# State-space convolution as four shifted products on TensorE, step sizes first, and a written-out token mixer

### What does this kernel compute?

```python
# state-space block: DI=256, NS=64, 4 heads, convolution over 4 rows, chunks of 128 rows
z, xBC, dt = split(x @ W_in)                       # 256, 384, 4 columns
conv = conv_b + sum(xp[:, k:k+L] * conv_w[:, k] for k in range(4))   # xp: xBC behind 3 rows of zeros
xh, B, C = split(silu(conv)); dt = softplus(dt + dt_bias)
# decays exp(segsum(dt*A)), a product in each chunk, a state carried from chunk to chunk
Y = (Y_diag + Y_off + xh * D) * silu(z)
out = (rmsnorm(Y) * norm_w) @ W_out @ W_lin + b_lin

# slice mixer: 8 heads of 64, 64 slices
sw = softmax(((x @ W_x.T + b_x) @ W_slice.T + b_slice) / temperature)  # per head, 2048 x 8 x 64
st = (x @ W_fx.T + b_fx).T @ sw / (sw.sum(tokens) + 1e-5)             # 64 slice tokens
ot = hydra(st)                                                       # 64 tokens only
out = (sw @ ot) @ out_w.T + out_b
```

### Which lines change?

The four taps are multiplied into four copies of the input weights (`w_taps`, by GpSimd), and `conv_in` sums four products with rows shifted by 0 to 3; ScalarE reads the sum twice (half, and tanh of half), and `tap` is gone. The raw step sizes of all tiles come first, in one bank, and the gate tiles are made in four lots between the first convolutions. In the last graph layer the combined logit weights are made during its first segment. The mixer's loop is written out, reads `hT` and `h_all` directly with no staged copies, has three buffers for `s_exp` and `s_sw` and four logit banks, and takes in the last group's add, norm and transposes between its tiles.

```diff
 def conv_in(g, q):                                  # TensorE
-    pe.matmul(ps[0:w, conv_bank(g, q), :], win_x[:, c0:c0 + w], hT[:, bass.ts(g + 1, 512)],
-              start=True, stop=True).then_inc(S("m_conv_in"), 1)
+    at = (g + 1) * 512
+    for k in range(HALO, -1, -1):
+        early = HALO - k if g is FIRST else 0
+        mm = pe.matmul(ps[0:w, conv_bank(g, q), early:512], w_taps[:, k, c0:c0 + w],
+                       hT[:, at + k - HALO + early:at + k - HALO + 512], start=(k == HALO), stop=(k == 0),
+                       skip_group_check=True)
+    mm.then_inc(S("m_conv_in"), 1)
...
-    warm(pe, 6, 42 if g is FIRST else 26)           # in front(g)
+    warm(pe, 6, 20 if g is FIRST else 8)
...
-    for q in range(NQ):
-        conv_in(FIRST, q)
+    pe.wait_ge(S("m_taps"), 4)
+    conv_in(FIRST, 0)
+    gate_rows(0)
+    conv_in(FIRST, 1)
+    gate_rows(1)
+    conv_in(FIRST, 2)
...
     segsum(0, 0)
-    warm(pe, 6, 26)
+    gate_rows(2)
+    gate_rows(3)
     pe.wait_ge(S("m_carry"), 1)
     segsum(0, 1)
     front(FIRST)
...
-def seed(g, q):                                     # ScalarE
-    act.copy(conv_raw[0:w, q, HALO:HALO + 512], ps[0:w, bank, :]).then_inc(S("m_conv_raw"), 1)
-    act.activation(conv[0:w, q, :], ps[0:w, bank, :], ACT.Identity, bias=conv_b[0:w, q:q + 1],
-                   scale=conv_w[0:w, q, HALO:HALO + 1]).then_inc(S("m_conv_seed"), 1)
+def conv_halves(g, q):
+    act.activation(conv[0:w, q, :], ps[0:w, bank, :], ACT.Identity, bias=conv_b[0:w, q:q + 1], scale=0.5)\
+        .then_inc(S("m_conv_half"), 1)
+    act.activation(conv_tanh[0:w, q, :], ps[0:w, bank, :], ACT.Tanh, bias=conv_b[0:w, q:q + 1], scale=0.5)\
+        .then_inc(S("m_conv_tanh"), 1)
...
-def tap(g, q, k):                                   # VectorE, three for each part
-    dve.scalar_tensor_tensor(conv[0:w, q, :], conv_raw[0:w, q, k:k + 512], conv_w[0:w, q, k:k + 1],
-                             conv[0:w, q, :], ALU.mult, ALU.add).then_inc(S("m_conv_tap"), 1)
...
 segments = gat_segments(L)                          # last graph layer, TensorE
 spread_rise(*segments[0])
-warm(pe, 0, 12)
+if L == "L3":
+    slice_weights_tensor(pe)
+else:
+    warm(pe, 0, 12)
...
+if L == "L3" and k == SEG0[L] and j in (4, 7, 10):  # VectorE, between the weights of the first segment
+    slice_weights_vector(dve, (j - 4) // 3)
...
+pe.wait_ge(S("att_pos"), NG)                        # mixer, TensorE
+for i in range(3):
+    logits(i)
+pe.wait_ge(S("att_neg"), NG)
+warm(pe, 2, 26)
+for i in range(NT):
+    if i == 7:
+        norm_tensor(pe, n, NG - 1, 5)
+    if i + 3 < NT:
+        logits(i + 3)
+    on_tile(pe, "s_sw", i)
+    pe.matmul(ps[:, 4, :], h_all[:, i, :], s_sw[:, i % 3, :], start=False, stop=False,
+              skip_group_check=True).then_inc(S("s_A"), 1)
+    on_tile(pe, "s_swT", i - 2)
+    for k in range(4):
+        mm = pe.transpose(ps[:, 2 + i % 2, k * P:(k + 1) * P], s_sw[:, i % 3, k * P:(k + 1) * P], ident[:, :])
+    mm.then_inc(S("s_turned"), 1)
...
+for i in range(NT):                                 # mixer, VectorE
+    if i + 2 < NT and i:
+        centred(i + 2)
+    dve.tensor_reduce(s_sum[:, b, :], by_head(s_exp[:, i % 3, :]), AX.X, ALU.add).then_inc(S("s_summed"), 1)
+    dve.reciprocal(s_rec[:, b, :], s_sum[:, b, :]).then_inc(S("s_rec"), 1)
+    if i == 0:
+        centred(2)
+        add_rows(dve, "L3", NG - 1)
+    if i == 1:
+        add_negative(dve, "L3", NG - 1)
+    if i == 3:
+        norm_stats(dve, n, NG - 1)
+    if i == 5:
+        norm_vector(dve, n, NG - 1)
```

More of the change, by code:

```diff
@@ L278, in norm_stats, with rooted_by_pool @@
                 dve.bn_aggr(mean_var[:, i, :], stats[:, i, :]).then_inc(S("mean_var"), 1)
+        def rooted_by_pool(n, c):
+            return n == 4 or n == 7 and c == NG - 1
         def norm_pool(pool, n, c):
@@ L462, in gat_tensor, with exponential @@
                 gates(pe, 0, n + 1, NG - 1, 4 + (NG - 1) % 2)
+        def exponential(act, L, c):
+            if L == "L1":
+                return
+            act.wait_ge(S("att"), {"L0": 0, "L3": 2 * NG}[L] + c + 1)
+            act.activation(elu[:, c % 2, :, :], att[:, c % 2, :, :], ACT.Exp).then_inc(S("elu"), 1)
         def gat_scalar(act, L, n):
@@ L537, in gat_scalar, with add_rows, add_negative @@
                 hT_high(act, n + 1, NG - 1)
+        def add_rows(dve, L, c):
+            tiles = slice(4 * c, 4 * c + 4)
+            at = {"L0": 0, "L1": NG, "L3": 2 * NG}[L] + c + 1
+            dve.wait_ge(S("att"), at)
+            if L == "L1":
+                dve.tensor_tensor(x[:, tiles, :], x[:, tiles, :], att[:, c % 2, :, :], ALU.add)\
+                    .then_inc(S("x_updates"), 1)
+            else:
+                dve.scalar_tensor_tensor(x[:, tiles, :], att[:, c % 2, :, :], 0.0, x[:, tiles, :],
+                                         ALU.max, ALU.add).then_inc(S("elu_sum"), 1)
+        def add_negative(dve, L, c):
+            if L == "L1":
+                return
+            tiles = slice(4 * c, 4 * c + 4)
+            at = {"L0": 0, "L3": NG}[L] + c + 1
+            dve.wait_ge(S("elu"), at)
+            dve.wait_ge(S("elu_sum"), at)
+            dve.scalar_tensor_tensor(x[:, tiles, :], elu[:, c % 2, :, :], 1.0, x[:, tiles, :],
+                                     ALU.min, ALU.add).then_inc(S("x_updates"), 1)
         def gat_vector(dve, L, n):
@@ L972, in conv_bank @@
         def conv_bank(g, q):
-            return q if g is FIRST else 5
+            return 6 if g is FIRST and q == 1 else 5
         def mamba_groups(eng, body):
@@ L980, in mamba_tensor, with gate_rows @@
         def mamba_tensor(pe, n):
-            pe.wait_ge(S("mamba_loaded"), 16 * 10)
+            pe.wait_ge(S("mamba_loaded"), 16 * 9)
             hT_ready(pe, n)
             for k in range(2):
-                mm = pe.matmul(ps[:, 5, k * P:(k + 1) * P], wout_T[:, k, :], w_lin[:, :], start=True, stop=True)
+                mm = pe.matmul(ps[:, 7, k * P:(k + 1) * P], wout_T[:, k, :], w_lin[:, :], start=True, stop=True)
             mm.then_inc(S("m_proj"), 1)
-            pe.wait_ge(S("m_halved"), later("m_halved", 3))
             for i in range(NT):
[L989 to L993, removed]
+                mm = pe.matmul(ps[:, 4, i * NH:(i + 1) * NH], hT[:, i * P:(i + 1) * P], win_zd[:, DI:DI + NH],
+                               start=True, stop=True)
+            mm.then_inc(S("m_dt_raw"), 1)
+            def gate_rows(c):
+                for i in range(4 * c, 4 * c + 4):
+                    if i >= 4:
+                        pe.wait_ge(S("m_z_gate"), i - 3)
+                    pe.matmul(ps[:, i % 4, 0:DI], hT[:, i * P:(i + 1) * P], win_zd[:, 0:DI], start=True, stop=True)\
+                        .then_inc(S("m_zd"), 1)
             def conv_in(g, q):
@@ L1094, in mamba_scalar @@
         def mamba_scalar(act, n):
-            act.wait_ge(S("mamba_loaded"), 16 * 10)
+            act.wait_ge(S("mamba_loaded"), 16 * 9)
             act.activation(exp_A[:, :], small_in[:, 1, :], ACT.Exp).then_inc(S("m_expA"), 1)
[L1097 to L1101, removed]
             act.wait_ge(S("m_dt_abs"), 1)
@@ L1138, in rows @@
                     act.copy(xb_rows[:, i, :], ps[:, 4 + i % 2, 0:DI + NS]).then_inc(S("m_rows"), 1)
-            for q in range(NQ):
-                seed(FIRST, q)
+            act.wait_ge(S("m_halved"), later("m_halved", 2))
+            conv_halves(FIRST, 0)
+            gate_tanh(0)
+            conv_halves(FIRST, 1)
+            gate_tanh(1)
+            conv_halves(FIRST, 2)
             act.wait_ge(S("m_cum"), 1)
@@ L1145, in mamba_scalar @@
             decays(0, 0)
-            for q in range(NQ):
-                tanh(FIRST, q)
+            gate_tanh(2)
+            gate_tanh(3)
             rows(FIRST)
@@ L1168, in body @@
                     if not last and i < NQ:
-                        seed(g, i)
-                    if not last and i >= 1:
-                        tanh(g, i - 1)
+                        conv_halves(g, i)
                     if i >= 1:
@@ L1265, in mamba_vector @@
                 .then_inc(S("m_dt_abs"), 1)
+            dve.wait_ge(S("m_proj"), later("m_proj", 1))
+            dve.memset(ones[:, :], 1.0).then_inc(S("m_clear"), 1)
+            dve.memset(state[:, :], 0.0).then_inc(S("m_clear"), 1)
+            for k in range(2):
+                dve.tensor_scalar(w_proj[:, k, :], ps[:, 7, k * P:(k + 1) * P], norm_w[:, k:k + 1], None, ALU.mult)\
+                    .then_inc(S("m_clear"), 1)
             dve.wait_ge(S("m_dt_ln"), 1)
@@ L1311, in mix @@
                     .then_inc(S("m_mix"), 1)
-            for q in range(NQ):
-                for k in range(HALO):
-                    tap(FIRST, q, k)
-            for q in range(4):
-                silu(FIRST, q)
+            gate_rows(0)
+            silu(FIRST, 0)
+            gate_rows(1)
+            silu(FIRST, 1)
+            gate_rows(2)
+            silu(FIRST, 2)
+            silu(FIRST, 3)
```

(174 more changed lines are left out.)

255 lines of the change are left out of this document (67 added, 188 removed).

### What does the profiler show before the change?

One profiled execution on the slowest core, in us unless ns is written; L12 is line 12 of the kernel. 1 busy time (PEld: TensorE's weight loads), 2 busy tenths in 40 slices (PEclk: granted clock), 3 DMA queues, 4 the chain that ended last, 5 costly groups with the idle time before them and its releaser, 6 DMA issues.

```text
span 986.3 us, 15836 instructions
## 1 busy us (share of the span) xinstructions
PE 909.3 (92%) x5667; PEld 736.5 (75%) x5667; DVE 704.6 (71%) x1422; ACT 583.0 (59%) x1004; POOL 191.5 (19%) x192
## 2 busy tenths in 40 slices
PE   5998999989988978978999999999999999978798
PEld 4998778869976545546668887778779999943467
DVE  3897699858977786763455677776558998867661
ACT  5886788657745443323127888888478777535330
POOL 3001122000013475632100121220000000027700
PEclk9999999999999997878999999999999999979999
DMA  9930343100000000010003111120000000040001
GB/s 193 213 63 1 102 161 107 44 1 1 2 1 1 1 1 1 1 27 18 1 1 113 64 65 64 65 86 34 1 2 1 2 1 2 1 168 0 1 1 44
DMA packets 29706, 40.74 MB, mean 41 GB/s; under 512 B 4704, under 2 KB 25840, under 8 KB 27312
## 3 DMA queue, kind: packets, MB, share of 16 engines
q1 hardware_dynamic: 21312, 31.38, 9.8%
q0 software_dynamic: 8320, 8.39, 5.2%
HBM read 46.97 MB, written 1.18 MB: 49 GB/s over the span
## 4 chain that ended last, share of the span: by engine, by line
PE 71%; DVE 13%; issue 6%; POOL 4%; ACT 3%; DMA 2%; DVEq 0%; POOLq 0%; SPq 0%; ACTq 0%
PE ps L719 25%; PE ps L452 22%; PE ps L1431 4%; PE ps L321 3%; DMA adjT<-in_adjT 2%; PE ps L1677 1%; DVE h_parts L847 1%; POOL big L1749 1%; PE ps L426 1%; DVE stats L275 1%; PE ps L1073 1%; PE ps L329 1%; DVE big L1281 1%; PE ps L749 1%; PE ps L745 1%
## 5 line engine op out<-in xcount | busy, mean ns | idle before, releaser
L452 PE MATMUL ps<-G,big 128*128 128x129 f32 x2048 | 234.6, 275 | 2.7 <-DVE big L578 2.6
L452 PEld LDWEIGHTS ps<-G,big 128*128 128x128 f32 x2048 | 231.1, 192 | 4.2 <-DVE big L578 3.5
L578 DVE SCALAR_TENSOR_TENSOR big<-big,F,adjT 128x512 f32<-128x512 f32 x256 | 184.3, 747 | 29.6 <-PE ps L452 7.8
L514 ACT ACTIVATE big<-ps,KF 128x512 f32<-128x512 f32 x256 | 157.9, 703 | 17.8 <-DVE big L578 14.4
L719 PE MATMUL ps<-h_parts,w_parts 128*128 128x512 f32 x576 | 163.4, 393 | 2.8 <-DVE h_parts L847 2.7
L719 PE MATMUL ps<-hT_parts,w_parts 128*128 128x512 f32 x576 | 164.1, 396 | 0.0
L847 DVE TENSOR_TENSOR h_parts<-big,h_parts 128x1024 fp32r<-128x1024 f32 x96 | 124.4, 1296 | 49.9 <-ACT h_parts L789 49.7
L784 ACT ACTIVATE big<-ps,b_T 128x512 f32<-128x512 f32 x192 | 131.4, 687 | 38.7 <-PE ps L719 38.6
L719 PEld LDWEIGHTS ps<-h_parts,w_parts 128*128 128x128 f32 x576 | 106.6, 188 | 30.0 <-DVE h_parts L847 5.9
L719 PEld LDWEIGHTS ps<-hT_parts,w_parts 128*128 128x128 f32 x576 | 109.8, 191 | 23.4
L789 ACT CAST h_parts<-big 128x1024 fp32r<-128x1024 f32 x96 | 100.8, 1050 | 4.6 <-ACT big L784 0.3
(11 more groups left out here) (303 smaller groups left out, 1196.8 us busy)
## 6 DMA issues: line engine op xcount, KB each, us to landing
big<-comb_L SPq DMA_DIRECT2D x16, 1024.0 KB, 4.8
adjT<-in_adjT POOLq DMA_DIRECT2D x8, 1024.0 KB, 31.0
expert_in<-in_L_ffn_W SPq DMA_DIRECT2D x16, 256.0 KB, 5.0
adjT<-in_L_hyinT SPq DMA_DIRECT2D x1, 2336.0 KB, 10.0
expert_in<-in_L_ffn_W SPq DMA_DIRECT2D x16, 128.0 KB, 4.5
x<-in_x SPq DMA_DIRECT2D x4, 256.0 KB, 4.7
adjT<-in_L_hyoutT SPq DMA_DIRECT2D x1, 1024.0 KB, 5.8
out<-x SPq DMA_DIRECT2D x4, 256.0 KB, 2.3
```

What stands on the lines that cost most here:

```text
L452: mm = pe.matmul(ps[:, b0 + i // 2, i % 2 * VC:(i % 2 + 1) * VC], PR[:, j % SLOTS, i * P:(i + 1) * P], G[:, sign, j, :], start=(j == 0 and ...
L514: act.activation(scaled[:, j % AHEAD, :], ps[:, 6 + k % 2, :], ACT.Identity, bias=0.0, scale=KF[:, sign, j:j + 1]).then_inc(S("scaled"), 1)
L578: dve.scalar_tensor_tensor(PR[:, j % SLOTS, :], scaled[:, j % AHEAD, :], F[:, sign, j:j + 1], adjT[:, j, c * 512:(c + 1) * 512], ALU.min i ...
```

### How fast was the old version?

| | |
|---|---|
| median of 3 runs | 987.42 us (984.93 to 990.68) |
| profiled execution, its own time | 988.26 us |
| its span in the trace | 986.3 us |
| mean granted TensorE clock | 0.962 of full speed |
| TensorE matmuls busy | 909.3 us (92%) |
| VectorE / ScalarE / GpSimd busy | 704.6 / 583.0 / 191.5 us |
| chain that ended last, by engine | PE 71%, DVE 13%, issue 6%, POOL 4%, ACT 3%, DMA 2% |

### What did the forecast say?

It took TensorE to pace the state-space groups and the mixer's loop. From 987.4 us it took 8 (head), 3 (groups) and 19 (mixer), added 1 for weights in the attention: 958 us, between 943 and 976.

### Faster or slower?

Change in run time: +0.54%.

The changed kernel takes 992.68 us (median of 15 runs, 987.06 to 997.5) against 987.42 us before (15 runs, 984.55 to 990.68). The ratio is 1.0054, with a 95% interval of 1.0034 to 1.0073: about half a per cent slower, where 3% faster was forecast. The profiled execution has a span of 993.5 us, 7.2 us more than that of before; at 995.3 us it is one of the longer of its fifteen runs, so its span shows about 2 us more loss than the medians do.

The account below looks back on a forecast made before the run.

Parts of the forecast that it names:

- The head of the state-space stage: State-space stage's start: step sizes first, gate tiles spread among convolutions and no taps take about 8 us off.
- The three groups: State-space groups with a convolution: VectorE loses 7.8 us of taps, TensorE becomes pacer; about 1 us each won, 3 us.
- the fast price: State-space groups: 0.87 us per added shifted product on TensorE, 7.8 us for nine; forecast to hold nearly.
- The weights in the last attention: Last attention: VectorE's work for the mixer's weights, made there, costs perhaps 1 us back.
- The mixer: Behind the last attention: about 3 us lead-in, loop paced by TensorE's 47 us plus 2 for the norm; 19 us less.
- The way to the other side: State-space groups: 27 added products at 2.02 us add 54 us, less 23 of taps; near 991 us; slower given 0.03.
- the slow price: State-space groups: 2.02 us per added shifted product on TensorE, 18 us for nine.

Follow-up runs that it names:

- the mixer's part alone: The kernel before with only the token mixer's change (written-out loop, three buffers, logit weights made in the last attention): 984.01 us, ratio 0.9967 to before.
- the state-space part alone: The kernel before with only the state-space change (four shifted products per part, step sizes first, no taps on VectorE): 995.1 us, ratio 1.0057 to before.

### Why was the prediction wrong?

The main cause: the change takes taps off VectorE and waits and weights out of two lead-ins, and gives TensorE more products in stretches that TensorE already fills. The forecast counted what would go and hardly what TensorE would have to do in its place. The mixer's loop and lead-in did become 14.4 us shorter, but in the profiled execution the state-space stage became 8.0 us and the last attention 8.6 us longer, and the sum is slower. Up to 7.6 of the 8.0 us go with the granted clock: in the profiled execution of a kernel with the same state-space code, which differs only in where the mixer's weights are made, the stage took 157.1 us, 0.4 more than before. The 11 us that the forecast wanted from this stage did not come in either. Leaving out three of the four shifted products alone shortened the state-space stage from 164.7 to 143.7 us, and the kernel's one run took 974.2 us; the mixer's part alone took 984.0 us, a ratio of 0.9967 to before; the state-space part alone took 995.1 us, a ratio of 1.0057.

**The head of the state-space stage, forecast 8 us shorter, was 5.2 us longer.** This step failed. It counted the waits that would go (10.31 us for the step sizes, 4.59 us of fillers) and not the TensorE work that would come: sixteen step-size products in 6.46 us, and twelve convolution products in 12.34 us (5.50 + 3.42 + 3.42) for three before. Nor were the 10.31 us idle time of TensorE: GpSimd waited, while TensorE made gate tiles and convolution parts, as its timeline before shows (start us, duration us; in brackets its own wait ahead of them).

```profile
292.48 6.14 PE L992 MATMUL ps<-win_zd,hT 128*128 128x260 f32 x24 [2.17 <-DVE big L1256]
299.92 2.81 PE L1002 MATMUL ps<-hT,win_x 128*128 128x512 f32 x6 [1.30 <-DVE big L1256]
```

Of the 10.31 us, from 292.3 to 302.6, TensorE waited little more than 1.30. After the change TensorE works in the head without a wait, so each added product counts in full. With one product for each part the head took 25.0 us, 1.6 us less than before: that is about what the new order is worth without the added products. In the execution with the stage of 157.1 us, in which the clock held through the step-size products (3.52 us instead of 6.46), the head took 28.5 us, still 1.9 longer than before.

**The three groups, forecast 3 us shorter, were 3.2 us longer.** The mechanism was right, TensorE paces and most products run at the fast price (3.44 us for four). The mis-sized term is what the taps were worth: 7.8 us a group on VectorE, but the groups with one product for each part took 16.1 us less than before in all, 5.4 a group, fillers included. The products' 7.7 us a group were nearly all on the path: without the nine products the groups fell by 7.7, 6.2 and 5.4 us.

**The weights in the last attention, forecast to cost 1 us, cost 8.6.** The forecast priced VectorE's steps only. TensorE's sixteen products (thirty-two records) were left out, though the attention is a row of TensorE products end to end. The chain of waits of the changed kernel:

```profile
747.15 2.48 PE ps L1569 x16
749.63 3.41 PE ps L1571 x16
753.04 3.74 PE ps L456 x16
756.78 1.71 PE ps L427 x8
...
765.51 0.69 DVE c_rest L1781
766.22 0.43 DVE c_parts L1784
...
767.39 0.76 DVE big L608
768.20 6.52 PE ps L456 x56
```

The weights' products take 5.9 us ahead of the first attention products; these then run 3.74 us for sixteen records, where before they took 2.02 us, and TensorE waits again at 766 to 768 us for VectorE's last steps. Spreading the products among the attention's, at a full clock, left the stretch at 134.2 us. Putting the weights back behind the attention brought it to 125.8 us and made the mixer 11.2 us longer, so of the 11.2 us that the move takes off the mixer, 2.6 were kept.

**The mixer, forecast 19 us shorter, was 14.4.** Loop and lead-in take 56.5 us against 52 in the forecast. The lead-in takes 7 us and not 3, since three tiles' logits and 2.84 us of fillers stand in it. The loop takes 49 us as forecast, but by luck: the forecast had it paced by 47 us of TensorE work and 2 of the inserted norm, and TensorE is busy only 36.83 us of it. GpSimd, busy 36.41 us, stands in the chain at nearly every tile; TensorE waits 12.2 us for GpSimd, and GpSimd 12.7 us for VectorE. The rows by line of the changed kernel from 888 to 937 us:

```profile
L1602 PE MATMUL ps<-big 128*128 128x512 f32 x32 | 17.5, 628 | 12.2 <-POOL big L1745 12.2
L1745 POOL TENSOR_TENSOR big<-big,s_rec 128x512 f32<-128x512 f32 x15 | 15.7, 1043 | 12.7 <-DVE s_rec L1813 12.7
```

And 11.2 of the 14.4 us are the weights that moved into the attention: with the weights put back behind it, lead-in and loop took 67.7 us, 3.2 less than before.

**Two stretches that compute the same were 5 us longer**, which the forecast had no term for. One part has a cause that the trace shows. GpSimd multiplies the taps into the weights at the start of the second attention, while VectorE norms the rows there. From the changed kernel's timeline (start us, duration us):

```profile
207.43 3.85 POOL L1990 TENSOR_TENSOR big<-big,win_x 128x384 f32<-128x384 f32 x4 [35.63 <-DMA big<-in_L_conv_taps]
207.50 0.94 DVE L304 SCALAR_TENSOR_TENSOR shift<-mean_var,rstd 128x4 f32<-128x4 f32 x1
208.36 2.04 DVE L308 TENSOR_SCALAR big<-x,mean_var,rstd 128x128 f32<-128x128 f32 x2
```

The same operations take 0.16 and 0.60 us two microseconds earlier in that trace, so VectorE loses about 2.2 us beside these four operations of GpSimd. The Trainium skill's page "SBUF — State Buffer", section "SBUF: two separate sides", says that GpSimd and VectorE, the latter in a 2-port mode or with two SBUF inputs, share a pair of ports as an exclusive lock, held for a whole instruction; the trace agrees, as the small operation of 0.16 us lasts until about the first GpSimd operation's end. The same operations of GpSimd run in the kernel whose narrow products were spread among wide ones, and there the stretch up to the state-space stage was 1.2 us shorter than before, so this loss alone does not settle the stretch. The rest of the 5 us is TensorE at the low clock at a layer's end and in fillers, which differs from one execution to the next: 32 fillers in the layer behind the state-space block took 6.59 us, where they took 5.02 before.

**The way to the other side** that the forecast named, the added products at the slow price throughout, did not come: in the groups six of nine parts ran at 3.44 us for four products. The loss in the groups needed no slow price throughout; the low clock added to the loss in the head.

### What carries over to other kernels?

Work that moves to the engine that paces a stretch costs its full price there, however idle it leaves the engine that it came from: before counting a wait as won, add up the pacing engine's own new rows in that stretch, and those of every stretch that work is moved into. "Made ahead of time" is free only where the engine that makes it has idle time; here 11.2 us taken off a lead-in came back as 8.6 us in an attention that TensorE filled. The lead-in that starts on finished tiles and the loop with one more buffer paid 3.2 us together in one profile; they were not run apart.

### What did the runs show of the hardware?

**The clock can fall while TensorE issues narrow products without a gap.** In the changed kernel TensorE issues the step-size products from 290.9 to 297.4 us, and the granted clock falls from 1.00 to 0.50 meanwhile, though TensorE is busy 4.00 of 4.00 us (windows of the changed kernel):

```profile
290.00:294.00 4.00, 3.77 (x21) 3.80 (x22) 0.00 (x0) 1.58 (x3) 3.83 (x1) 0.62 0.00 0
294.00:298.00 4.00, 4.00 (x17) 3.72 (x18) 0.55 (x3) 0.07 (x1) 0.67 (x1) 0.50 0.00 0
```

0.50 is the lower level, 1.2 GHz. It fell the same way in the logit weights' products (0.50 from 750 to 758 us). In the kernel with wide products between them it stayed at 1.00 from 286 to 302 us, and was 0.64 in the 4 us behind a wait of 2.21 us. Waits shortly before may have a part in it, which no run takes apart: TensorE was busy 2.92 of the 4 us ahead of 290 and 0.61 of the 2 us from 744 to 746. Waits alone were not enough in the kernel before, where the clock stayed at 1.00 from 284 to 292 us with TensorE busy 2.69 and 2.31 of 4 us.

**The moment at which it falls differs between executions.** In the profiled execution with the weights behind the attention, the state-space code is that of the changed kernel, but the clock held through the step-size products and fell only behind them:

```profile
290.00:294.00 4.00, 3.43 (x31) 3.46 (x32) 0.00 (x0) 1.92 (x3) 3.50 (x1) 1.00 0.00 0
294.00:298.00 4.00, 4.00 (x11) 2.13 (x11) 1.93 (x8) 1.80 (x3) 1.20 (x3) 0.57 0.00 0
```

These products took 3.52 us instead of 6.46, and the whole stage 157.1 us instead of 164.7, as long as before the change (156.7). So in the profiles the state-space stage costs from 0.4 to 8.0 us more than before, and the difference goes with the clock. The timed runs go the same way: the changed kernel's shortest run (987.06 us) has a mean granted clock of 0.964 and its longest (997.5 us) of 0.952, and those of the state-space part alone 0.967 (990.6 us) and 0.954 (1001.1 us). In which stretch a timed run loses its clock was not profiled, and this stays open.
